# Seven half-width products for four tiles in place of eight, with the sums kept in seeded PSUM

**Profiler page.** The page is one execution under the profiler, slowest core; times in us unless marked ns, Lnnn a source line. Parts: engine busy times, 40 slices in busy tenths (PEclk is TensorE's granted clock), DMA queues, the critical chain, the costliest instruction groups (busy, mean ns, idle before and its releaser), DMA issues.

```text
span 376.4 us, 4434 instructions
## 1 busy us (share of the span) xinstructions
PE 363.9 (97%) x1601; PEld 301.0 (80%) x1601; DVE 212.2 (56%) x206; ACT 75.5 (20%) x76; POOL 153.1 (41%) x72
## 2 busy tenths in 40 slices
PE   2799999999999999999999999999999999999997
PEld 0589888888888888888888888888888888888886
DVE  1783596556556655665565566556655655565322
ACT  1443132212211221222122112212221221122100
POOL 0321385354345434533553454345435534543400
DMA  8999669994939499593949869394976949222223
GB/s 181 295 239 210 108 191 273 249 293 88 247 133 221 203 163 283 99 249 138 230 176 171 275 116 260 118 228 169 192 254 124 280 109 257 122 111 111 111 98 127
DMA packets 72949, 70.59 MB, mean 188 GB/s; under 512 B 2032, under 2 KB 67824, under 8 KB 68720
## 3 DMA queue, kind: packets, MB, share of 16 engines
q1 hardware_dynamic: 72656, 70.00, 74.0%
q10 hardware_dynamic: 288, 0.52, 0.5%
HBM read 36.96 MB, written 33.55 MB: 187 GB/s over the span
## 4 chain that ended last, share of the span: by engine, by line
PE 96%; DMA 2%; SPq 1%; DVE 1%; issue 0%; POOL 0%; POOLq 0%
PE banks L400 31%; PE banks L401 31%; PE banks L402 31%; PE banks L420 2%; PE banks L376 2%; DMA w_e<-in_L_cond_weight_matrix 2%; SPq L160 1%; DVE x_lo L304 0%; DVE w_hi L310 0%; SPq L169 0%; PE banks L365 0%; POOL w_e L221 0%; DVE y L357 0%; POOLq L218 0%
## 5 line engine op out<-in xcount | busy, mean ns | idle before, releaser
L229 POOL TENSOR_TENSOR x_lo<-x_t,x_hi 128x1024 fp32r<-128x1024 f32 x62 | 149.5, 2412 | 192.4 <-ACT x_hi L251 192.4
L400 PE MATMUL banks<-w_hi,x_hi 128*128 128x512 f32 (+1 forms) x508 | 197.0, 388 | 0.0
L402 PE MATMUL banks<-w_hi,x_lo 128*128 128x512 f32 (+1 forms) x508 | 196.8, 387 | 0.0
L401 PE MATMUL banks<-w_lo,x_hi 128*128 128x512 f32 (+1 forms) x508 | 196.8, 387 | 0.0
L297 DVE TENSOR_TENSOR y<-banks,bias 128x1024 f32<-128x1024 f32 x63 | 77.1, 1224 | 137.1 <-PE banks L402 137.1
L279 DVE STREAM_TRANSPOSE x_t<-x_raw 128x512 f32<-128x512 f32 x128 | 128.4, 1081 | 12.3 <-DMA x_raw<-in_x 12.3
L251 ACT CAST x_hi<-x_t 128x1024 fp32r<-128x1024 f32 x64 | 67.4, 1055 | 268.3 <-PE banks L402 239.2
L402 PEld LDWEIGHTS banks<-w_hi,x_lo 128*128 128x128 f32 x508 | 95.4, 188 | 19.6
L400 PEld LDWEIGHTS banks<-w_hi,x_hi 128*128 128x128 f32 x508 | 95.4, 188 | 19.5
L401 PEld LDWEIGHTS banks<-w_lo,x_hi 128*128 128x128 f32 x508 | 95.4, 188 | 19.3
L376 PE MATMUL banks<-w_hi,x_hi 128*128 128x512 f32 x8 | 3.5, 531 | 8.0 <-DVE w_hi L310 8.0
(11 more groups left out here) (29 smaller groups left out, 27.4 us busy)
## 6 DMA issues: line engine op xcount, KB each, us to landing
out<-y SPq DMA_DIRECT2D x31, 1024.0 KB, 3.9
x_raw<-in_x SPq DMA_DIRECT2D x60, 512.0 KB, 8.7
x_raw<-in_x SPq DMA_DIRECT2D x16, 128.0 KB, 6.8
w_proj_sb<-in_L_cond_W_proj SPq DMA_DIRECT2D x1, 1024.0 KB, 8.0
w_u<-in_L_cond_weight_matrix SPq DMA_DIRECT2D x1, 1024.0 KB, 9.7
w_e<-in_L_cond_weight_matrix ACTq DMA_DIRECT2D x2, 256.0 KB, 3.9
w_e<-in_L_cond_weight_matrix SPq DMA_DIRECT2D x2, 256.0 KB, 6.0
out<-y SPq DMA_DIRECT2D x1, 512.0 KB, 2.6
```

Source lines behind the costliest of these rows:

```text
L229: pool.tensor_tensor(x_lo[s][:, :, :, :], x_t[s][:, :, :, :], x_hi[s][:, :, :, :].bitcast(F32), ALU.subtract).then_inc(lo_ready, 1)
L400: pe.matmul(bank, a_hi[:, j, :], b_hi[:, j, cols], start=(j == 0), stop=False)
L401: pe.matmul(bank, a_hi[:, j, :], b_lo[:, j, cols], start=False, stop=False)
L402: last = pe.matmul(bank, a_lo[:, j, :], b_hi[:, j, cols], start=False, stop=(j == NJ - 1))
```

**Timings so far.**

| what | value |
|---|---|
| time, median of 3 runs | 378.09 us (378.06 to 379.09) |
| the profiled execution | 378.14 us, its span in the trace 376.4 us |
| TensorE matmul (PE) busy | 363.9 us, 97% of the span, 1601 matmuls |
| VectorE (DVE) busy | 212.2 us, 56% |
| ScalarE (ACT) busy | 75.5 us, 20% |
| GpSimd (POOL) busy | 153.1 us, 41% |
| a ScalarE copy of 128x1024 (L251) | 1055 ns, 64 of them |
| plain float32 matmuls of 128 columns (L420) | 32 in 7.5 us |
| chain that ended last | PE 96%, DMA 2% |
| traffic | 36.96 MB read, 33.55 MB written, 187 GB/s |

**Computes.**

```python
def reference(x, cond, weight_matrix, W_proj, b_proj):
    # x: (128, 128, 512)   cond: (128, 512)   all float32
    u = gelu(cond @ W_proj + b_proj, approximate=False)
    W_u, W_e = weight_matrix[:512], weight_matrix[512:]
    logits = (u @ W_u)[:, None, :] + einsum('bnd,dc->bnc', x, W_e)
    return x + logits
```

**Modification.** The first eight tiles are computed as before. The other 120 form 30 quads of four tiles. A quad is a 2 x 2 block matrix: two upper and two lower tiles by even and odd blocks of features; W_e is one too, in even and odd blocks of rows and left and right halves of columns. One level of Strassen's scheme (Winograd's form) computes the quad's result from seven block products in place of eight. Each product is 12 matmuls of 256 columns. Four sums of weight blocks are made and split once. For each quad, S1 to S4 are made by VectorE and GpSimd, and seven operands are split by ScalarE (high parts), GpSimd and VectorE (low parts). PSUM banks are seeded with the bias, or with another bank's content, by ScalarE copies, and the products accumulate on top of them; two snapshots per quad are copied to SBUF and added back by VectorE. TensorE runs the products in a period in which the last product of the quad before stands third. Quads use two sets of buffers in turn. The bias product is plain float32, without split operands.

```diff
+        head_raw = sb("head_raw", [P, HEAD * TILE])
+        quad_raw = [sb(f"quad_raw{s}", [P, QUAD * TILE]) for s in range(2)]
+        work = [sb(f"work{s}", [P, 6 * S]) for s in range(2)]
+        hi = [sb(f"hi{s}", [P, 7 * S], F32R) for s in range(2)]
+        lo = [sb(f"lo{s}", [P, 7 * S], F32R) for s in range(2)]
+        y = [sb(f"y{s}", [P, QUAD, C]) for s in range(2)]
+        snap2 = [sb(f"snap2_{s}", [P, T, H]) for s in range(2)]
+        snap5 = [sb(f"snap5_{s}", [P, T, H]) for s in range(2)]
...
+        t_hi = sb("t_hi", [P, 4, T, H], F32R)
+        t_lo = sb("t_lo", [P, 4, T, H], F32R)
...
+            def period(k, p, load, store):
+                if load:
+                    sp.wait_ge(a22_turned, k + 1)
+                    load_quad(k + 2, p)
+                if store:
+                    sp.wait_ge(c12_out, k)
+                    sp.wait_ge(c11_out, k)
+                    sp.wait_ge(c21_out, k)
+                    sp.dma_start(out[:, bass.ds(HEAD + (k - 1) * QUAD, QUAD), :],
+                                 y[1 - p][:, :, :]).then_inc(stored[1 - p], 16)
...
+            b_of = w_e[:, :, :].rearrange("p (j e) (h c) -> p e h j c", e=2, h=2)
+            b11, b12, b21, b22 = b_of[:, 0, 0], b_of[:, 0, 1], b_of[:, 1, 0], b_of[:, 1, 1]
+            pool.wait_ge(w_diag_ready, NJ)
+            pool.tensor_tensor(t_sum[0], b12, b11, ALU.subtract).then_inc(t_summed, 1)
+            pool.tensor_tensor(t_sum[2], b22, b12, ALU.subtract).then_inc(t_summed, 1)
+            pool.wait_ge(t_summed, 1)
+            pool.tensor_tensor(t_sum[1], b22, t_sum[0], ALU.subtract).then_inc(t_summed, 1)
+            pool.wait_ge(t_summed, 3)
+            pool.tensor_tensor(t_sum[3], b21, t_sum[1], ALU.subtract).then_inc(t_summed, 1)
+            for n in range(4):
+                pool.wait_ge(t_hi_ready, n + 1)
+                pool.tensor_tensor(t_lo[:, n, :, :], t_sum[n], t_hi[:, n, :, :].bitcast(F32),
+                                   ALU.subtract).then_inc(t_lo_ready, 1)
...
+            def prepare(k, p):
+                pool.wait_ge(up_hi, k + 1)
+                pool.tensor_tensor(slot(lo[p], UP, 2), a_up[p], slot(hi[p], UP, 2).bitcast(F32),
+                                   ALU.subtract).then_inc(up_lo, 1)
+                pool.wait_ge(s2_ready, k + 1)
+                pool.tensor_tensor(s4[p], a12[p], s2[p], ALU.subtract).then_inc(s4_ready, 1)
+                pool.wait_ge(s2_hi, k + 1)
+                pool.tensor_tensor(slot(lo[p], S2), s2[p], slot(hi[p], S2).bitcast(F32),
+                                   ALU.subtract).then_inc(s2_lo, 1)
+                pool.wait_ge(s4_hi, k + 1)
+                pool.tensor_tensor(slot(lo[p], S4), s4[p], slot(hi[p], S4).bitcast(F32),
+                                   ALU.subtract).then_inc(s4_lo, 1)
+                pool.wait_ge(s3_hi, k + 1)
+                pool.tensor_tensor(slot(lo[p], S3), s3[p], slot(hi[p], S3).bitcast(F32),
+                                   ALU.subtract).then_inc(s3_lo, 1)
+                pool.wait_ge(a22_hi, k + 1)
+                pool.tensor_tensor(slot(lo[p], A22), a22[p], slot(hi[p], A22).bitcast(F32),
+                                   ALU.subtract).then_inc(a22_lo, 1)
...
+            def up(k, p, first):
+                act.wait_ge(up_turned, k + 1)
+                if first:
+                    act.wait_ge(multiplied, 2 * p + 1)
+                else:
+                    act.wait_ge(m2_done, k - 1)
+                act.copy(slot(hi[p], UP, 2), a_up[p]).then_inc(up_hi, 1)
+            def part(k, p, first, ready, source, at, used, done):
+                act.wait_ge(ready, k + 1)
+                if first:
+                    act.wait_ge(multiplied, 2 * p + 2)
+                else:
+                    act.wait_ge(used, k - 1)
+                act.copy(slot(hi[p], at), source).then_inc(done, 1)
+            def hi_s1(k, p, first):
+                part(k, p, first, s1_ready, s1, S1, m5_done, s1_hi)
+            def hi_s2(k, p, first):
+                part(k, p, first, s2_ready, s2[p], S2, m6_done, s2_hi)
+            def hi_a22(k, p, first):
+                part(k, p, first, a22_turned, a22[p], A22, m4_done, a22_hi)
+            def hi_s4(k, p, first):
+                part(k, p, first, s4_ready, s4[p], S4, m3_done, s4_hi)
+            def hi_s3(k, p, first):
+                part(k, p, first, s3_ready, s3[p], S3, m7_done, s3_hi)
+            def seed_a(k, p, first):
+                if first:
+                    act.wait_ge(evacuated, (2, 4)[p])
+                    act.wait_ge(bias_copied, 1)
+                else:
+                    act.wait_ge(c21_out, k - 1)
+                act.copy(a_bank[p], bias[:, left].unsqueeze(1).to_broadcast([P, T, H])).then_inc(a_seeded, 1)
+            def seed_c(k, p, first):
+                if first:
+                    act.wait_ge(evacuated, (2, 3)[p])
+                    act.wait_ge(bias_ready, 1)
+                else:
+                    act.wait_ge(c12_out, k - 1)
+                act.copy(c_bank[p], bias_step[:, :].unsqueeze(1).to_broadcast([P, T, H])).then_inc(c_seeded, 1)
+            def c21(k, p):
+                act.wait_ge(m4_done, k + 1)
+                act.copy(y[p][:, lower, left], a_bank[p]).then_inc(c21_out, 1)
+            def period(k, p, first, ahead):
+                act.wait_ge(m1_done, k + 1)
+                if first and p == 0:
+                    act.wait_ge(evacuated, 3)
+                else:
+                    act.wait_ge(c11_out, k)
+                act.copy(b_bank, a_bank[p]).then_inc(b_seeded, 1)
+                early = first and p == 0
+                if ahead:
+                    seed_c(k + 1, 1 - p, early)
+                    up(k + 1, 1 - p, early)
+                act.wait_ge(m5_done, k + 1)
+                if not first:
+                    act.wait_ge(c22_out, k - 1)
+                act.copy(snap5[p][:, :, :], c_bank[p]).then_inc(snap5_taken, 1)
+                if not (first and p == 0):
+                    c21(k - 1, 1 - p)
+                if ahead:
+                    seed_a(k + 1, 1 - p, early)
+                    hi_s1(k + 1, 1 - p, early)
+                act.wait_ge(m6_done, k + 1)
+                if not first:
+                    act.wait_ge(c12_out, k - 1)
+                act.copy(snap2[p][:, :, :], a_bank[p]).then_inc(snap2_taken, 1)
+                if ahead:
+                    hi_s2(k + 1, 1 - p, early)
+                    hi_a22(k + 1, 1 - p, early)
+                    hi_s4(k + 1, 1 - p, early)
+                    hi_s3(k + 1, 1 - p, early)
+                act.wait_ge(m2_done, k + 1)
+                act.wait_ge(stored[p], stores_before(k, p))
+                act.copy(y[p][:, upper, left], b_bank).then_inc(c11_out, 1)
+            up(0, 0, True)
+            hi_a22(0, 0, True)
+            hi_s1(0, 0, True)
+            hi_s2(0, 0, True)
+            hi_s3(0, 0, True)
+            hi_s4(0, 0, True)
+            seed_a(0, 0, True)
+            seed_c(0, 0, True)
+            period(0, 0, True, True)
+            period(1, 1, True, True)
+            with act.Fori(1, QUADS // 2 - 1) as it:
+                for p in range(2):
+                    period(it * 2 + p, p, False, True)
+            period(QUADS - 2, 0, False, True)
+            period(QUADS - 1, 1, False, False)
+            c21(QUADS - 1, 1)
...
+            def turn_quad(k, p, first):
+                dve.wait_ge(quad_loaded[p], (k - p) * (LOADS // 2) + LOADS)
+                rows = raw_rows(quad_raw[p], QUAD)
+                low = rows[:, :, lower, :].rearrange("p m n (j e k) -> p e m (n j) k", e=2, k=Q)
+                if first:
+                    dve.wait_ge(multiplied, 2 * p + 1)
+                    dve.wait_ge(head_lo_ready, 1)
+                else:
+                    dve.wait_ge(s4_ready, k - 1)
+                transpose(a_up[p], rows[:, :, upper, :].rearrange("p m n (j k) -> p m (n j) k", k=Q)).then_inc(
+                    up_turned, 1)
+                if first and p == 0:
+                    dve.wait_ge(evacuated, 1)
+                else:
+                    dve.wait_ge(s3_ready, k)
+                transpose(a21, low[:, 0]).then_inc(a21_turned, 1)
+                if first:
+                    dve.wait_ge(head_lo_ready, 2)
+                else:
+                    dve.wait_ge(a22_lo, k - 1)
+                transpose(a22[p], low[:, 1]).then_inc(a22_turned, 1)
+            def combine_quad(k, p, first):
+                dve.wait_ge(a21_turned, k + 1)
+                dve.wait_ge(a22_turned, k + 1)
+                if not (first and p == 0):
+                    dve.wait_ge(s1_lo, k)
+                    dve.wait_ge(s2_ready, k)
+                dve.tensor_tensor(s1, a21, a22[p], ALU.add).then_inc(s1_ready, 1)
+                dve.wait_ge(up_turned, k + 1)
                 if not first:
+                    dve.wait_ge(s3_lo, k - 1)
+                dve.tensor_tensor(s3[p], a11[p], a21, ALU.subtract).then_inc(s3_ready, 1)
```

(214 more changed lines are left out.)

234 lines of the change are left out of this document (116 added, 118 removed).

**Outcome.** Run time went down by 3.4%.

The changed kernel took 365.55 us (median of 4 runs, 363.83 to 365.92) beside 378.20 us before (median of 4): a ratio of 0.966 (95% interval 0.964 to 0.968), 12.65 us less. The forecast was 361 us with a range of 356 to 371. The time lies in the range, 4.5 us above the point.

The account below looks back on a forecast made before the run. The prediction took TensorE's matmul starts to bound the kernel: 378.1 - 24.9 (main part) + 2 (waits) + 3.5 (quad 0's seed) + 0.9 (bias product) + 1 (last product) = 360.6 us, predicted as 361, range 356 to 371.

Parts of the forecast that it names:

- the main part: Thirty quads: 84 matmuls of 256 columns replace 48 of 512, 10.88 to 10.05 us per quad, 24.9 us less in all.
- the side engines fit: Per quad, VectorE 8.5 us, ScalarE 8.5 and GpSimd 8.4 to 9.7 all fit into TensorE's 10.05 us, GpSimd barely.
- the two bounds: GpSimd's 512-element pass lies between half of 2.41 us and 1.46 us, from a line through 128 and 1,024 elements.
- The 2 us set aside for waits: Main part: 0 to 0.3 us per quad for waits that don't fit, 2 us as the likely sum.
- quad 0's seed: Before quad 0: bias and two evacuations come first, the seed stands last in ScalarE's order; TensorE stands about 3.5 us.
- The wait before the last product: At the kernel's end: the last product waits for an addition, 1 us more.
- The bias product in plain float32: At the ends of the kernel: the bias product in plain float32 costs about 0.9 us more.
- The strongest way to slower: Main part: GpSimd's passes stretch beside busy VectorE to over 11.3 us per quad, about 390 us; slower given 0.05.

**Why the prediction was right, and where its sum was off.**

**Right: the main part, the cause of the gain.** The kernel got faster because TensorE, which alone sets the time of the main part, needs 10.08 us of matmuls for four tiles in place of 10.88: 84 of 256 columns at 0.120 us in place of 48 of 512 at 0.227. That is 24.2 us over 30 quads, of which the two ends of the kernel gave 11.2 back. The forecast was that TensorE alone sets the time there, that a matmul of 256 columns costs 0.120 us and one of 512 columns 0.227, and that a quad of four tiles falls from 10.88 to 10.05 us, 24.9 us in all. Measured: 0.120 us per start, 10.08 us per quad (GpSimd's long pass recurs at 200.33, 210.41 and 220.49 us), 24.2 us without the half clock and the last wait. With the kernel before run as eight half-width products the time was 397.2 us in one run, 0.120 us per start, so the width costs what it costs in any scheme; with 11 of 84 matmuls per quad left out the changed kernel fell by 40 us to 325.6 in one run, 30 x 11 x 0.12 = 39.6, so nothing but TensorE's starts held the period. The Trainium skill (TensorE: Matmul & The Clock Gate, Back-to-back issue gap) has N/2.4 + 2.5 ns for an isolated warm gap, which gives, as an estimate, 109 ns at 256 columns and 216 at 512. For a stream of matmuls with weight loads the Trainium skill has about 131 ns at 512 columns. These traces show 120 and 227 ns in such a stream, 11 ns above the first and far above the second, and the measured figures decide.

**Right: the side engines fit.** The forecast was that the work of VectorE, ScalarE and GpSimd fits into TensorE's time, at 8.5, 8.5 and 8.4 to 9.7 us per quad. TensorE never waits in the main part. VectorE and ScalarE were busy 75% of it, 7.5 us per quad, so 1 us less each than forecast, and GpSimd 87%, 8.8 us; its pass of 512 elements took 1.30 us, between the two bounds of 1.2 and 1.46. The 2 us set aside for waits were not needed.

**Right in kind: quad 0's seed.** The step said that the PSUM seed of quad 0 stands last in ScalarE's order, so that TensorE stands 3.5 us before quad 0. It stood 2.9 us (52.37 to 55.24). The wait before the last product was 1.0 us, as said. The bias product in plain float32 cost 0.7 us where 0.9 was said: it took 3.04 us in place of 2.76, and the first matmul behind it 0.4 us more.

**Wrong: the head up to the bias.** At the ends the sum held only quad 0's seed, the bias product and the last product, as if all else there ran as before. This is the step that failed. GpSimd had been nearly idle while VectorE made the low parts of W_e; the change puts four sums there. VectorE's passes then took 1.50 us each in place of 0.69, the second pair of tiles (chunk 1) came 3.1 us later, and the half clock behind the wait cost 1.6 us more: 4.7 us. With these sums moved behind that stretch the kernel took 361.2 us in place of 365.6; with four additions of other data in their place the passes were slow again (5.28 us for four, in one run).

**Not foreseen: the clock.** A wait was priced at its length. In the changed kernel the granted clock read 0.50, 1.2 GHz, for 3.4 us at each of the two waits of 2.6 to 2.9 us, which cost 1.6 us on chunk 1 and 1.4 us on quad 0. With the seeds moved ahead the kernel took 362.5 us, 3.0 us less: 2.4 us of the wait and part of this. With both moves the profiled clock was 1.000 and the time 357.5 us.

The sum, by spans in us:

| term | forecast | measured |
|---|---|---|
| main part | -24.9 | -24.2 |
| waits inside it | +2 | 0 |
| wait before quad 0 | +3.5 | +2.9 |
| half clock behind it | none | +1.4 |
| bias product | +0.9 | +0.7 |
| chunk 1 late and at half clock | none | +4.7 |
| last product waits | +1 | +1.0 |
| behind the last matmul (3.4 in place of 2.9) | none | +0.5 |
| sum | -17.5 | -13.0 |

The spans differ by 12.9 us. The forecast's point was low since 6.1 us of the head were missing from it, with 1.2 us more in the main part and behind the last matmul. That it was only 4.5 us off is partly luck: the waits inside the main part, the seed and the bias product came out 2.8 us smaller. The range did not hang on this, since without it the time would have been near 368 us.

**The strongest way to slower** was that GpSimd's passes stretch beside a busy VectorE to over 11.3 us a quad. In the main part they didn't: 1.30 and 2.41 us, the latter the same as before. The stretching is real, but it came in the head, on both engines, and what cost time there was VectorE's.

**What to carry to other kernels.**

A scheme that trades fewer multiplications for narrower matmuls is priced by the distance between starts at the new width: here 84 x 0.120 against 48 x 0.227 us, 7% where the count says 12.5%. When work is put on an engine that was idle, look at what its neighbour does in that stretch, above all VectorE passes with both operands in SBUF beside GpSimd. At the seam between two regimes, place the seeds and evacuations that the first product needs by when their inputs arrive: here waits of 2.6 to 2.9 us cost 1.4 to 1.6 us more in clock.

**What the runs showed of the hardware.**

- VectorE's passes of 512 elements with both operands in SBUF took 0.69 us alone and 1.32 to 1.50 us beside GpSimd, on average of four, and GpSimd's took 1.43 to 1.74 us then and 1.30 in the main part. In the main part, with GpSimd 87% busy, VectorE's passes with one operand in PSUM stayed at 0.69 us. The Trainium skill (SBUF — State Buffer, SBUF: two separate sides) has an exclusive shared port pair that VectorE needs for two SBUF inputs. Which passes were slow agrees with it. The Trainium skill also has the pair as a lock that one side holds for a whole instruction. These durations do not show that: with the four other additions in that place, VectorE's four passes (2.74 us alone) and GpSimd's four (5.0 us, at 1.25 from start to start) were all done within 6.2 us, so they overlapped in part.
- The half clock at a wait isn't certain: it came at the wait of 2.7 us before quad 0 in the changed kernel and in the one with the sums moved, and not in the one with the other additions, with the same wait. The four runs of the changed kernel had mean clocks of 0.984 to 0.994 and times of 365.9 to 363.8 us in that order. The Trainium skill (TensorE: Matmul & The Clock Gate, What's actually happening) calls the slow clock the default that activity lifts. The traces agree as far as the fall goes: in all profiles of the changed kernel and its variants it came only at the end of idle stretches of 2.1 to 2.9 us or up to 1.6 us behind them. The granted clock does not show all of it: near the start of both kernels two matmuls of 512 columns took 0.86 us (14.26 to 15.12 us in the changed kernel), the pace of the half clock later on, where the profile reads 1.00.
- A plain float32 product of four matmuls of 512 columns, which the trace lists as eight, took 3.04 us, and twelve float32r ones 2.76 us.
